# Setting up the attention's two small products in 64-row tiles instead of block-diagonal copies

## The chip, the cores and the metric

The kernel runs on one core of a Trainium2 chip. The metric is the time of one launch on the device in microseconds (us); below a microsecond, times are also given in ns. The core's engines run side by side and wait for each other through semaphores: TensorE (PE in the profile, its weight loads PEld), VectorE (DVE), ScalarE (ACT), GpSimd (POOL), and SyncE (SP), which here issues DMAs. A name with a q (SPq, PEq) is an engine's sequencer.

## The reference

x has 4 batches of 1024 tokens of width 256, and the context has 4 batches of 77 tokens of width 192. Two layers follow each other, each a cross-attention and a feed-forward part (a mixture of experts), both added to x. What the change touches is the attention, with 8 heads in the first layer and 16 in the second, all of width 64:

```python
q = (x @ Wq).reshape(B, Nq, HEADS, DIM_HEAD)
k = (context @ Wk).reshape(B, context.shape[1], HEADS, DIM_HEAD)
v = (context @ Wv).reshape(B, context.shape[1], HEADS, DIM_HEAD)
sim = jnp.einsum('bihd,bjhd->bhij', q, k) * SCALE
attn = jax.nn.softmax(sim, axis=-1)
out = jnp.einsum('bhij,bjhd->bihd', attn, v)
return out.reshape(B, Nq, HEADS * DIM_HEAD) @ Wo + bo
```

x in it is the layer norm of x, SCALE is 1/8, and everything is float32.

## The kernel before

**Algebra.** As a batch has only 77 context tokens, q is never made. For each head h the kernel makes G_h = SCALE * Wq_h K_h^T (256 x 77) and V'_h = V_h Wo_h (77 x 256), so that the scores of a tile of 128 tokens are xn G and its output is P V'. Eight heads are treated together: G has 2 row blocks (kd) of 128 x 616 and V' has 616 rows, held in 5 chunks of 128. G, V', xn^T and P^T are each kept as a rounded part and a remainder (hi and lo), and a product is made of hi*hi, lo*hi and hi*lo. G and V' themselves are made in full float32, of which each matmul leaves two records in the trace.

**Passes and steps.** attention_phase runs once per layer (a0, a1). A pass is one batch and one group of 8 heads: 4 passes in a0, 8 in a1. A pass has 8 units, one per tile of 128 tokens. In step s TensorE does, in this order: the transposes of a normalised tile of x (prep, L460; in a1 only in the passes of a batch's first group), the 12 matmuls of the scores of unit s (L482), one setup use, the 5 transposes of the probabilities of unit s-2 (L492), and the 15 matmuls with V' of unit s-3 (attend, L502). ScalarE normalises x (L330), copies PSUM out (hi of the prep L527, hi of the setup L267 and L270, P^T twice, L541 and L542) and takes the exponential (L535). VectorE takes the maximum (L583), subtracts it (L590), sums (L595), takes the reciprocal (L600), adds to the residual (L608), takes statistics of x, and makes the lo parts (prep L572, setup L275 and L280). GpSimd multiplies the exponentials by the reciprocal (L674, in place), makes the lo part of P^T (L679), and in a0 and in a batch's first group in a1 adds the bias (L686).

**The order** is written out by hand: each engine's list of work is a loop over s, and semaphores with counts tie them. A wait in the list holds up all that stands behind it on that engine.

**The setup.** K^T and V^T lie with two heads in 128 partitions (head 2r in rows 0 to 63, head 2r+1 in rows 64 to 127), and so do Wq^T and Wo. To use all 128 rows for a pair, K^T of a pair is laid out block-diagonally in kdiag (128 rows, 2 x 77 columns, the off-diagonal blocks zero), and V^T likewise in vdiag, at offsets that let one load of 128 columns take the piece of a chunk of V' that a pair contributes:

```python
pe.matmul(bank[:, bass.ts(k, 2 * NC)], wqT[:, g * GP + pair, bass.ts(kd, P)],
          kdiag[:, q % 2, pair, :, :].rearrange("p o j -> p (o j)"), start=True, stop=True)
pe.matmul(bank[:, bass.ts(c - c0, D)], vdiag[:, h * PW + c * P:h * PW + c * P + P],
          wo[:, g * GP + h, :], start=(h == inside[0]), stop=(h == inside[-1]))
```

ScalarE places the blocks (place_k L286, place_v L292), GpSimd zeroes both tensors once per layer (L445, L446). A pass needs 4 uses for G (one per kd and half, 2 matmuls each) and 3 for V' (3, 4 and 1 matmuls). For pass 0 of a layer the block in front of the steps makes them (the head of the layer); for pass q+1 they stand one by one in steps 0 to 6 of pass q, all in PSUM bank 7, which they share with the prep. The head of a0 also makes K^T and V^T of both layers (L364): 8 projections for a0, then 8 of a1's K^T ahead of the setup and 8 of a1's V^T between the setup uses, 7 of these uses taking one or two each. A projection is 4 records.

## Time and profile before

| what | us |
|---|---|
| median of 3 runs (1134.9 to 1135.77) | 1135.07 |
| the profiled execution: its own time | 1131.16 |
| the profiled execution: its span | 1129.4 |
| granted TensorE clock, mean over the span | 0.948 of full |
| TensorE busy | 995.9 (88%) |
| VectorE busy | 754.9 (67%) |
| ScalarE busy | 545.5 (48%) |
| GpSimd busy | 533.3 (47%) |

The profile is of one execution, 3.91 us below the median of the timed runs. Its span runs from the first to the last instruction; 1.76 us of its own time lie outside. The layers follow each other: a0 runs from 0 to about 206 us, its feed-forward part to about 618, a1 to about 958, and the last feed-forward part to the end. Busy time of an engine is the time in which it had an instruction; TensorE at work is not yet TensorE at full speed, as its clock has two levels, 1.2 and 2.4 GHz, and the granted clock tells which share of full speed a stretch had.

### The profile page before, as it was taken

Reading aid. Unit: us, or ns where it says so; the run is one execution under the profiler, and the core shown is the slowest. Engines: PE = TensorE matmul, PEld = TensorE weight load, DVE = VectorE, ACT = ScalarE, POOL = GpSimd, SP = SyncE. Lnnn points to the kernel's source line nnn. Section 1 sums busy time; section 2 is a strip of 40 time slices with the busy share of each in tenths; the row PEclk is TensorE's granted clock in tenths of the full one; section 3 lists DMA queues with packets and bytes.
Section 4 is the critical chain, followed back from the end, with each engine's and each line's share of the span. In section 5 each row is a group of like instructions: output and inputs, shape, how many; then the busy total and the mean of one; then the engine's idle time right before and its main releaser. Section 6 shows DMA issues by size and latency. Waiting matters only on the chain. (4 is left out here: it accounts for less than half of the span.)

```text
span 1129.4 us, 18851 instructions
## 1 busy us (share of the span) xinstructions
PE 995.9 (88%) x6856; PEld 918.8 (81%) x6856; DVE 754.9 (67%) x1613; ACT 545.5 (48%) x1144; POOL 533.3 (47%) x478
## 2 busy tenths in 40 slices
PE   6899999659999999999998699999999997447772
PEld 4688999537899999999998699999999996137772
DVE  2289878675676666766744477877777776557661
ACT  3466666233343343333421555756666653337561
POOL 2067778693010011002000266765766676567884
PEclk8899999869999999999999899999999999859897
DMA  9000000040210202202100000000000002946774
GB/s 285 1 1 2 1 1 1 2 149 1 75 50 27 75 1 75 74 0 74 56 21 1 8 1 1 1 1 1 1 1 1 1 1 71 325 126 149 174 156 45
DMA packets 49442, 57.63 MB, mean 51 GB/s; under 512 B 5000, under 2 KB 45520, under 8 KB 49360
## 3 DMA queue, kind: packets, MB, share of 16 engines
q1 hardware_dynamic: 43216, 48.15, 13.5%
q0 software_dynamic: 6144, 8.39, 4.5%
q8 instruction: 51, 0.84, 0.3%
q14 instruction: 31, 0.25, 0.1%
HBM read 43.95 MB, written 12.58 MB: 50 GB/s over the span
## 5 line engine op out<-in xcount | busy, mean ns | idle before, releaser
L1032 ACT ACTIVATE f0.hid<-banks,f0.b 128x512 f32<-128x512 f32 x128 | 88.4, 690 | 230.1 <-PE banks L909 225.9
L926 PE MATMUL banks<-f0.w_hi,f0.h_hi 128*128 128x256 f32 x512 | 146.2, 286 | 0.0
L926 PE MATMUL banks<-f0.w_hi,f0.h_lo 128*128 128x256 f32 x512 | 142.8, 279 | 0.0
L926 PE MATMUL banks<-f0.w_lo,f0.h_hi 128*128 128x256 f32 x512 | 142.5, 278 | 0.0
L679 POOL TENSOR_TENSOR a1.pT_lo<-a1.pT,a1.pT_hi 128x640 fp32r<-128x640 f32 x64 | 100.5, 1571 | 84.3 <-ACT a1.pT L542 84.3
L1117 DVE CAST f0.h_hi<-f0.hid 128x512 fp32r<-128x512 f32 x128 | 56.3, 440 | 122.6 <-ACT f0.hid L1032 122.4
L91 POOL TENSOR_TENSOR wait_carry<-one 128x1 f32<-128x1 f32 x35 | 7.8, 224 | 270.8 <-DVE f0.xn L1098 148.3
L909 PE MATMUL banks<-f0.xT_hi,f0.w_hi 128*128 128x512 f32 x256 | 101.3, 396 | 8.5 <-DVE f0.w_lo L1111 8.5
L909 PE MATMUL banks<-f0.xT_hi,f0.w_lo 128*128 128x512 f32 x256 | 101.8, 398 | 0.0
L909 PE MATMUL banks<-f0.xT_lo,f0.w_hi 128*128 128x512 f32 x256 | 101.6, 397 | 0.0
L926 PEld LDWEIGHTS banks<-f0.w_hi,f0.h_hi 128*128 128x128 f32 x512 | 96.7, 189 | 5.3 <-issue 1.1
L926 PEld LDWEIGHTS banks<-f0.w_hi,f0.h_lo 128*128 128x128 f32 x512 | 97.0, 190 | 3.9
L502 PE MATMUL banks<-a1.v_hi,a1.pT_hi 128*128 128x256 f32 x320 | 95.6, 299 | 1.9 <-POOL a1.pT_lo L679 1.9
L926 PEld LDWEIGHTS banks<-f0.w_lo,f0.h_hi 128*128 128x128 f32 x512 | 96.6, 189 | 0.0
L1119 DVE TENSOR_TENSOR f0.h_lo<-f0.hid,f0.h_hi 128x512 fp32r<-128x512 f32 x128 | 90.4, 706 | 4.4
L502 PE MATMUL banks<-a1.v_lo,a1.pT_hi 128*128 128x256 f32 x320 | 90.4, 282 | 0.0
L502 PE MATMUL banks<-a1.v_hi,a1.pT_lo 128*128 128x256 f32 x320 | 90.3, 282 | 0.0
L674 POOL TENSOR_TENSOR a1.ex<-a1.ex,a1.rc 128x616 f32<-128x616 f32 x64 | 77.9, 1218 | 21.9 <-DVE a1.rc L600 20.2
L482 PE MATMUL banks<-a1.g_hi,a1.xT_hi 128*128 128x308 f32 x256 | 81.5, 318 | 0.0
L482 PE MATMUL banks<-a1.g_hi,a1.xT_lo 128*128 128x308 f32 x256 | 78.4, 306 | 0.0
L482 PE MATMUL banks<-a1.g_lo,a1.xT_hi 128*128 128x308 f32 x256 | 78.0, 305 | 0.0
L1712 POOL DMA_INDIRECT out<-f1.yo,f1.rows x32 | 55.5, 1734 | 21.2 <-issue 7.6
(254 smaller groups left out, 3107.1 us busy)
## 6 DMA issues: line engine op xcount, KB each, us to landing
stage<-f_w SPq DMA_DIRECT2D x16, 1024.0 KB, 6.3
stage<-f_w SPq DMA_DIRECT2D x48, 256.0 KB, 4.0
x_res<-x_in SPq DMA_DIRECT2D x4, 1024.0 KB, 11.0
xn_rows<-f1.xn SPq DMA_DIRECT2D x4, 1024.0 KB, 5.6
out<-x_res SPq DMA_DIRECT2D x4, 1024.0 KB, 10.2
stage<-a_wqT SPq DMA_DIRECT2D x1, 1024.0 KB, 6.7
stage<-a_wo SPq DMA_DIRECT2D x1, 1024.0 KB, 9.0
a0.w_next<-a_wk SPq DMA_DIRECT2D x1, 768.0 KB, 7.8
```

The source lines that it names most:

```text
L91: ins = engine.tensor_tensor(spare, self.one[:], self.one[:], ALU.mult)
L482: mm = pe.matmul(score_bank[u % 2][:, half, :], xt[:, kd, bass.ts(t, P)], gm[:, p, kd, bass.ts(half, HALF)], start=(i == 0), stop=(i == 3 ...
L502: mm = pe.matmul(av_bank[:, 0:D], pt[:, u % 2, bass.ts(c, P)], vm[:, p, c, :], start=(i == 0), stop=(i == 3 * NCH - 1))
L674: pool.tensor_tensor(e3, e3, rc[:, u % 2, :].unsqueeze(2).to_broadcast([P, GH, NC]), ALU.mult).then_inc(mul_done, 1)
L679: pool.tensor_tensor(pT_lo[:, u % 2, :], pT[:, u % 2, :], pT_hi[:, u % 2, :].bitcast(F32), ALU.subtract).then_inc(pT_lo_done, 1)
L909: mm = pe.matmul(h_bank[i % 2][:], w1_of(wt, j, kd, f), xt[:, kd, bass.ts(c, CHK)], start=(n == 0), stop=(n == 3 * KD - 1))
L926: mm = pe.matmul(y_of(i, t), ht[:, i % RING, bass.ts(t, P)], w2_of(wt, j, f), start=(f == 0 and n == 0 and t % 2 == 0), stop=(f == FT - 1 ...
L1032: act.activation(hid[:, i % 2, :], h_bank[i % 2][:], ACT.Gelu, bias=b1[:, j, f:f + 1]).then_inc(gelu_done, 1)
L1117: dve.tensor_copy(h_hi[:, i % RING, :], hid[:, i % 2, :]).then_inc(h_hi_done, 1)
L1119: dve.tensor_tensor(h_lo[:, i % RING, :], hid[:, i % 2, :], h_hi[:, i % RING, :].bitcast(F32), ALU.subtract).then_inc(h_lo_done, 1)
L1712: pool.indirect_dma_start(y_out.rearrange("b s d -> (b s) d"), bass.IndirectOffsetOnAxis(ap=rows[:, q, e:e + 1], axis=0), yo[:, e % R, q, ...
```

## The change

**G in row tiles.** kdiag is gone. For each kd one use makes all 8 heads: for each of the 4 pairs, head 2r from rows 0 to 63 of TensorE and head 2r+1 from rows 64 to 127, as two matmuls of 64 rows by 128 columns with 77 moved columns, straight from K^T, each parity into a PSUM bank of its own. ScalarE and VectorE split the two banks with one instruction each (616 columns). SCALE is applied when K^T is copied out of PSUM.

**V' in tiles.** The 616 rows of V' are ordered anew: chunks 0 to 3 hold the first 64 context tokens of a pair's two heads, chunk 4 holds the last 13 of all 8 heads, each in 16 rows. A chunk of 0 to 3 is two matmuls, each in a 64 x 64 tile ((0, 0) and (64, 64)), straight from V^T. Chunk 4 is 4 matmuls, one per pair, in column tiles of 32, out of vtail, a small tensor that ScalarE fills (64 x 4 x 13, twice a pass) and GpSimd zeroes (128 x 128). The setup has 5 uses: G in steps 0 and 2 (banks 6 and 7), V' in steps 4, 5 and 6 (bank 6).

**The probabilities** must stand in the new order too: GpSimd's multiplication is now two instructions (128 x 512 and 128 x 8 x 13), no longer in place, from ex into a new ring en of 2 buffers. ex has 4 buffers in a0 and 3 in a1. The transposes read en, chunk 4 first, which goes into unused columns of a score bank; ScalarE copies it first (two instructions), then bank 4 (two instructions). P^T so needs one bank for itself instead of two.

**New waits.** The transposes of unit s-2 also wait for the subtraction of unit s-1; the scores of unit s also wait for the tail copies of unit s-3; the multiplication waits for the transposes two units back; the subtraction waits for a multiplication instead of for transposes.

The core of the diff:

```diff
+        FULL = NCH - 1
+
+        def tail_bank(u):
+            return pr.bank[2 * ((u + 1) % 2) + 1][:, HALF:HALF + P]
...
+
+        V_USES = [range(0, 2), range(2, 4), range(4, 5)]
+        SETUP = KD + len(V_USES)
+        MISC = (6, 7)
+        SETUP_STEPS = (0, 2, 4, 5, 6)
...
+        FIRST = [(("setup", 0, 0), (4, 5)), (("setup", 0, 1), (6, 7)), (("setup", 0, 2), (0,)), (("setup", 0, 3), (1,)),
+                 (("setup", 0, 4), (4,)), (("prep", 0), (3,)), (("prep", 1), (2,))]
+        assert len(FIRST) == SETUP + AHEAD
+        last_of, at = {}, 0
...
-
-        def setup(pe, bank, q, j):
-            g = q % groups
-            if j < 2 * KD:
-                kd, half = divmod(j, 2)
-                for k in range(GP // 2):
-                    pair = half * GP // 2 + k
-                    mm = pe.matmul(bank[:, bass.ts(k, 2 * NC)], wqT[:, g * GP + pair, bass.ts(kd, P)],
-                                   kdiag[:, q % 2, pair, :, :].rearrange("p o j -> p (o j)"), start=True, stop=True)
-            else:
-                c0, m = V_USES[j - 2 * KD]
-                for c in range(c0, c0 + m):
-                    inside = [h for h in range(GP) if h * 2 * NC < (c + 1) * P and (h + 1) * 2 * NC > c * P]
-                    for h in inside:
-                        mm = pe.matmul(bank[:, bass.ts(c - c0, D)], vdiag[:, h * PW + c * P:h * PW + c * P + P],
-                                       wo[:, g * GP + h, :], start=(h == inside[0]), stop=(h == inside[-1]))
...
+        def setup(pe, banks, q, j):
+
+            b, g = q // groups, q % groups
+            if j < KD:
+                for r in range(GP):
+                    for odd in range(2):
+                        rows = slice(DH * odd, DH * odd + DH)
+                        mm = pe.matmul(pr.bank[banks[odd]][:, bass.ts(r, NC)], wqT[rows, g * GP + r, bass.ts(j, P)],
+                                       kT[rows, g * GP + r, bass.ts(b, NC)], start=True, stop=True)
+                return mm
+            bank = pr.bank[banks[0]]
+            for c in V_USES[j - KD]:
+                at = bass.ts(c % 2, D)
+                if c < FULL:
+                    for odd in range(2):
+                        rows = slice(DH * odd, DH * odd + DH)
+                        mm = pe.matmul(bank[rows, at], vT[rows, g * GP + c, b * NC:b * NC + DH], wo[rows, g * GP + c, :],
+                                       start=True, stop=True)
+                else:
+                    for r in range(GP):
+                        mm = pe.matmul(bank[r * TAILS:(r + 1) * TAILS, at], vtail[:, r, :], wo[:, g * GP + r, :],
+                                       start=True, stop=True)
             return mm
 
...
-        def place_k(act, q, odd):
-            b, g = q // groups, q % groups
-            lo = DH * odd
-            act.activation(kdiag[lo:lo + DH, q % 2, :, odd, :], kT[lo:lo + DH, g * GP:(g + 1) * GP, bass.ts(b, NC)],
-                           ACT.Copy).then_inc(kdiag_ready, 1)
```

and how the two banks are split:

```diff
+        def setup_hi(act, banks, q, j):
+            if j < KD:
+                return act.activation(g_by_parity(g_hi, q, j), by_parity(banks), ACT.Copy)
+            c = V_USES[j - KD]
+            return act.activation(v_hi[:, q % 2, c[0]:c[-1] + 1, :].rearrange("p c d -> p (c d)"),
+                                  pr.bank[banks[0]][:, 0:len(c) * D], ACT.Copy)
+
+        def setup_lo(dve, banks, q, j):
+            if j < KD:
+                return dve.tensor_tensor(g_by_parity(g_lo, q, j), by_parity(banks), g_by_parity(g_hi, q, j).bitcast(F32),
+                                         ALU.subtract)
+            c = V_USES[j - KD]
+            part = (slice(None), q % 2, slice(c[0], c[-1] + 1), slice(None))
+            return dve.tensor_tensor(v_lo[part].rearrange("p c d -> p (c d)"), pr.bank[banks[0]][:, 0:len(c) * D],
+                                     v_hi[part].bitcast(F32).rearrange("p c d -> p (c d)"), ALU.subtract)
```

```diff
-                    if j == 0:
-                        pe.wait_ge(kdiag_ready, 2)
-                    if j == 2 * KD:
-                        pe.wait_ge(vdiag_ready, 2)
+                    if j == 0 and load:
+                        pe.wait_ge(proj_copied, OWN)
                     if j == SETUP - 1:
-                        pe.wait_ge(misc_free, 1)
-                    setup(pe, FIRST_BANK[j], 0, j).then_inc(misc_written, 1)
+                        pe.wait_ge(vtail_ready, 2)
+                    reach(pe, misc_free, FIRST_USES[j][3])
+                    setup(pe, FIRST_USES[j][2], 0, j).then_inc(misc_written, 1)
...
-                act.wait_ge(diag_zeroed, 1)
-                for odd in range(2):
-                    place_k(act, 0, odd)
-                act.wait_ge(diag_zeroed, 2)
+                act.wait_ge(tail_zeroed, 1)
                 for odd in range(2):
                     place_v(act, 0, odd)
-                for odd in range(2):
-                    place_k(act, 1, odd)
...
-                pool.memset(kdiag[:], 0.0).then_inc(diag_zeroed, 1)
-                pool.memset(vdiag[:], 0.0).then_inc(diag_zeroed, 1)
+                pool.memset(vtail[:], 0.0).then_inc(tail_zeroed, 1)
```

```diff
             def scores(u):
                 _, _, p, t = place(u)
                 reach(pe, sub_done, u - 1)
+                reach(pe, tail_copied, u - 2)
                 pe.wait_ge(misc_free, used_before(u))
...
             def probs_transpose(u):
                 pe.wait_ge(mul_done, u + 1)
+                pe.wait_ge(sub_done, min(u + 2, UNITS))
                 reach(pe, pT_copied, u)
-                for c in range(NCH):
-                    bk = probT_bank[c // CPB]
-                    mm = pe.transpose(bk[:, bass.ts(c % CPB, P)], ex[:, u % ER, bass.ts(c, P)], pr.ident[:])
+                now = en[:, u % 2, :]
+                pe.transpose(tail_bank(u), now[:, bass.ts(FULL, P)], pr.ident[:])
+                for c in range(FULL):
+                    mm = pe.transpose(probT_bank[:, bass.ts(c, P)], now[:, bass.ts(c, P)], pr.ident[:])
                 mm.then_inc(tr_done, 1)
...
                 act.wait_ge(tr_done, u + 1)
                 reach(act, av_done, u - 1)
                 for dst in (pT_hi, pT):
-                    act.activation(dst[:, u % 2, 0:CPB * P], probT_bank[0][:], ACT.Copy)
-                    ins = act.activation(dst[:, u % 2, CPB * P:PW], probT_bank[1][:, 0:PW - CPB * P], ACT.Copy)
+                    ins = act.activation(dst[:, u % 2, FULL * P:PW], tail_bank(u), ACT.Copy)
+                ins.then_inc(tail_copied, 1)
+                for dst in (pT_hi, pT):
+                    ins = act.activation(dst[:, u % 2, 0:FULL * P], probT_bank[:], ACT.Copy)
                 ins.then_inc(pT_copied, 1)
...
             def score_sub(u):
                 dve.wait_ge(max_done, u + 1)
-                reach(dve, tr_done, u + 1 - ER)
+                reach(dve, mul_done, u + 1 - ER)
                 m = mx[:, u % 2, :].rearrange("p (a h) -> p a h", a=2).unsqueeze(3).to_broadcast([P, 2, GH // 2, NC])
...
             def normalise_probs(u):
                 pool.wait_ge(rec_done, u + 1)
-                e3 = ex[:, u % ER, 0:GW].rearrange("p (h j) -> p h j", h=GH)
-                pool.tensor_tensor(e3, e3, rc[:, u % 2, :].unsqueeze(2).to_broadcast([P, GH, NC]),
-                                   ALU.mult).then_inc(mul_done, 1)
+                reach(pool, tr_done, u - 1)
+                e3 = ex[:, u % ER, :].rearrange("p (h j) -> p h j", h=GH)
+                now = en[:, u % 2, :]
+                for lo, hi, width, part in ((0, DH, DH, now[:, 0:GH * DH]), (DH, NC, TAILS // 2, now[:, GH * DH:PW])):
+                    ins = pool.tensor_tensor(part.rearrange("p (h j) -> p h j", j=width)[:, :, 0:hi - lo], e3[:, :, lo:hi],
+                                             rc[:, u % 2, :].unsqueeze(2).to_broadcast([P, GH, hi - lo]), ALU.mult)
+                ins.then_inc(mul_done, 1)
```

Where instructions move, per engine, line by line of its program (columns: number in the engine's program, line, operation, out<-in, size, count).

ScalarE in the head of a0, before; kT and vT are the projections' copies, the place copies stand between them:

```order
2 L400 ACTIVATE kT<-banks 128x308 x4
3 L400 ACTIVATE vT<-banks 128x308 x4
4 L286 ACTIVATE a0.kdiag<-kT 64x4x77 x2
5 L292 ACTIVATE a0.vdiag<-vT 64x4x77 x2
6 L286 ACTIVATE a0.kdiag<-kT 64x4x77 x2
7 L400 ACTIVATE kT<-banks 128x308 x8
8 L267 ACTIVATE a0.g_hi<-banks 128x308
9 L400 ACTIVATE vT<-banks 128x308
10 L267 ACTIVATE a0.g_hi<-banks 128x308
```

and now:

```order
2 L424 ACTIVATE kT<-banks 128x308 x4
3 L424 ACTIVATE vT<-banks 128x308 x4
4 L316 ACTIVATE a0.vtail<-vT 64x4x13 x2
5 L424 ACTIVATE kT<-banks 128x308 x8
6 L299 ACTIVATE a0.g_hi<-banks 128x2x4x77
7 L424 ACTIVATE vT<-banks 128x308
8 L299 ACTIVATE a0.g_hi<-banks 128x2x4x77
```

Six place copies stood ahead of the copies of a1's K^T (kdiag and vdiag of pass 0 and kdiag of pass 1, two each); now two small ones stand there.

TensorE in the head of a1, before, from the end of the feed-forward part to the first prep:

```order
2800 L734 UNCONDITIONAL_BRANCH
2801 L360 UNCONDITIONAL_BRANCH
2802 L253 MATMUL banks<-a1.kdiag,stage 128x154 x8
2803 L260 MATMUL banks<-stage,a1.vdiag 128x256 x8
2804 L333 UNCONDITIONAL_BRANCH
2805 L456 UNCONDITIONAL_BRANCH
2806 L460 MATMUL banks<-ident,a1.xn 128x128 x6
```

and now:

```order
2822 L760 UNCONDITIONAL_BRANCH
2823 L385 UNCONDITIONAL_BRANCH
2824 L280 MATMUL banks<-kT,stage 128x77 x16
2825 L289 MATMUL banks<-stage,vT 64x256 x8
2826 L293 MATMUL banks<-stage,a1.vtail 32x256 x4
2827 L358 UNCONDITIONAL_BRANCH
2828 L474 UNCONDITIONAL_BRANCH
2829 L478 MATMUL banks<-ident,a1.xn 128x128 x6
```

16 matmuls of 128 rows have become 16 of 64 rows by 128 columns, 8 of 64 by 64, and 4 in column tiles of 32.

GpSimd in the first steps of a0, before (the bias, the multiplication, the lo part of P^T):

```order
17 L686 TENSOR_TENSOR x_res<-x_res,a0.bo 128x256 x3
18 L674 TENSOR_TENSOR a0.ex<-a0.ex,a0.rc 128x616
19 L686 TENSOR_TENSOR x_res<-x_res,a0.bo 128x256
20 L674 TENSOR_TENSOR a0.ex<-a0.ex,a0.rc 128x616
21 L679 TENSOR_TENSOR a0.pT_lo<-a0.pT,a0.pT_hi 128x640
22 L686 TENSOR_TENSOR x_res<-x_res,a0.bo 128x256
23 L674 TENSOR_TENSOR a0.ex<-a0.ex,a0.rc 128x616
24 L679 TENSOR_TENSOR a0.pT_lo<-a0.pT,a0.pT_hi 128x640
```

and now:

```order
16 L712 TENSOR_TENSOR x_res<-x_res,a0.bo 128x256 x3
17 L699 TENSOR_TENSOR a0.en<-a0.ex,a0.rc 128x512
18 L699 TENSOR_TENSOR a0.en<-a0.ex,a0.rc 128x8x13
19 L712 TENSOR_TENSOR x_res<-x_res,a0.bo 128x256
20 L699 TENSOR_TENSOR a0.en<-a0.ex,a0.rc 128x512
21 L699 TENSOR_TENSOR a0.en<-a0.ex,a0.rc 128x8x13
22 L705 TENSOR_TENSOR a0.pT_lo<-a0.pT,a0.pT_hi 128x640
```

The multiplication is two instructions where it was one; the order around it is the same.

## Rows read from the trace of the kernel before

**Rows 1.** Windows, one pass each of a1 and a0 (columns named in the first row).

```profile
core 0: us, PE busy (x) PEld busy (x) DVE busy (x) ACT busy (x) POOL busy (x), PEclk, DMA share, GB/s
829.11:867.50 38.39, 38.39 (x296) 37.83 (x295) 28.46 (x53) 24.07 (x58) 24.76 (x19) 1.00 0.01 1
...
132.60:172.16 39.56, 39.56 (x307) 39.00 (x306) 32.24 (x73) 27.16 (x66) 29.29 (x26) 1.00 0.01 1
```

**Rows 2.** Timeline of TensorE in a1: start, length, engine, line, operation, count.

```profile
801.41 0.69 PE L253 MATMUL banks<-a1.kdiag,stage 128*128 128x154 f32 x4
801.94 0.71 PE L492 MATMUL banks<-ident,a1.ex 128*128 128x128 f32 x5
...
810.96 1.46 PE L260 MATMUL banks<-stage,a1.vdiag 128*128 128x256 f32 x6
812.25 0.71 PE L492 MATMUL banks<-ident,a1.ex 128*128 128x128 f32 x5
```

**Rows 3.** Timeline of TensorE in the last feed-forward part, column tiles.

```profile
958.65 1.91 PE L1446 MATMUL banks<-f1.xT,choice_wg 128*32 128x512 f32 x8
960.49 2.24 PE L1511 MATMUL banks<-ident,f1.xn 128*128 128x128 f32 x16
```

**Rows 4.** Timeline, TensorE's weight loads around matmuls of 8 columns.

```profile
279.23 1.31 PEld L961 LDWEIGHTS banks<-f0.gate,f0.meanT 128*128 128x128 f32 x11
```

**Rows 5.** Timeline of TensorE in the head of a0.

```profile
17.27 2.24 PE L364 MATMUL banks<-a0.ctxT,a0.w_next 96*128 96x308 f32 x8
21.32 9.87 PE L364 MATMUL banks<-a0.ctxT,a0.w_next 96*128 96x308 f32 x24 [1.81 <-ACT kT L400]
31.02 0.69 PE L253 MATMUL banks<-a0.kdiag,stage 128*128 128x154 f32 x4
...
47.91 0.63 PE L460 MATMUL banks<-ident,a0.xn 128*128 128x128 f32 x4 [2.86 <-PEq L333]
```

**Rows 6.** Timeline of ScalarE in the head of a0.

```profile
17.93 0.94 ACT L286 ACTIVATE a0.kdiag<-kT 64x308 f32<-64x308 f32 x2
...
20.84 0.74 ACT L400 ACTIVATE kT<-banks 128x308 f32<-128x308 f32 x2
...
45.54 0.94 ACT L292 ACTIVATE a0.vdiag<-vT 64x308 f32<-64x308 f32 x2
```

**Rows 7.** Windows in the heads of a0 and a1, columns as in rows 1.

```profile
22.00:26.00 4.00, 4.00 (x9) 2.64 (x8) 1.11 (x12) 0.65 (x2) 1.84 (x2) 0.50 1.10 348
26.00:31.00 5.00, 5.00 (x16) 3.50 (x15) 0.00 (x0) 1.49 (x4) 0.00 (x0) 0.78 0.41 128
...
622.00:625.50 3.50, 3.15 (x12) 3.18 (x13) 0.00 (x0) 1.69 (x5) 1.95 (x2) 0.52 0.23 37
```

**Rows 8.** Timeline of the head of a1, three engines.

```profile
620.10 1.12 POOL L445 MEMSET a1.kdiag<- 128x1232 f32 x1 [53.88 <-POOLq L734]
...
621.26 0.94 ACT L286 ACTIVATE a1.kdiag<-kT 64x308 f32<-64x308 f32 x2 [6.52 <-POOL a1.kdiag L445]
...
622.35 3.91 PE L253 MATMUL banks<-a1.kdiag,stage 128*128 128x154 f32 x16 [4.23 <-ACT a1.kdiag L286]
626.09 3.61 PE L260 MATMUL banks<-stage,a1.vdiag 128*128 128x256 f32 x16
632.57 1.08 PE L460 MATMUL banks<-ident,a1.xn 128*128 128x128 f32 x4 [2.87 <-PEq L333]
```

**Rows 9.** Timeline of TensorE, waits for VectorE in a0.

```profile
56.00 0.41 PE L460 MATMUL banks<-ident,a0.xn 128*128 128x128 f32 x2 [1.12 <-DVE a0.g_lo L275]
...
97.96 0.79 PE L253 MATMUL banks<-a0.kdiag,stage 128*128 128x154 f32 x4 [1.23 <-DVE a0.xT_lo L572]
```

**Rows 10.** Timeline of GpSimd in a0.

```profile
186.29 0.73 POOL L686 TENSOR_TENSOR x_res<-x_res,a0.bo 128x256 f32<-128x256 f32 x1
187.15 1.22 POOL L674 TENSOR_TENSOR a0.ex<-a0.ex,a0.rc 128x616 f32<-128x616 f32 x1
189.05 1.56 POOL L679 TENSOR_TENSOR a0.pT_lo<-a0.pT,a0.pT_hi 128x640 fp32r<-128x640 f32 x1 [0.69 <-ACT a0.pT L542]
```

**Rows 11.** Timeline of VectorE in a1.

```profile
807.37 0.48 DVE L275 SCALAR_TENSOR_TENSOR a1.g_lo<-banks,a1.g_hi 128x308 fp32r<-128x308 f32 x1 [0.19 <-ACT a1.g_hi L267]
807.77 0.79 DVE L590 TENSOR_TENSOR a1.ex<-banks,a1.mx 128x616 f32<-128x616 f32 x1
```

129 lines of the change are left out of this document (58 added, 71 removed).

## The prediction, as it went on record

> **What bounds the kernel now.** I read the windows first, one per pass, to see which engine has no idle time. In a1 TensorE is busy in 38.39 of 38.39 us at full clock, and VectorE has 28.46, GpSimd 24.76 and ScalarE 24.07; in a0 it is the same with 39.56, 32.24, 29.29 and 27.16 [rows 1]. So in the steady state of both attentions only TensorE's own time counts, and everything moved between the other engines is free as long as it fits in the gaps. Then I read TensorE's timeline for what a setup use costs [rows 2], and the heads of a0 and a1 engine by engine, since there TensorE does wait: 1.81 us for a kT copy, 2.86 before the first prep [rows 5], and in a1 4.23 for kdiag [rows 8]. Last come the places where it waits for VectorE [rows 9], and GpSimd's gaps [rows 10]. Three places can change the time: the heads, the setup uses, and the first steps.
>
> **Head of a0: -6.2.** ScalarE places three pairs of blocks from 17.93 to 20.84 (.94 a pair), and only then copies kT; TensorE stops for 1.81 us, because its next projection wants the bank [rows 5, 6]. Right after it the granted clock is .50, then .78 [rows 7]. The two projections at 17.27 take 2.24 less an overlap, about 1.03 each (that is full clock: 4 records of .26); the six from 21.32 to 31.02 take 9.70. Now two copies of 52 elements a row stand where six of 308 stood; I take .5 us for the pair, an estimate. Then ScalarE is free at about 18.4, when the first projection ends, and the chain of eight runs on: 17.27 + 8 x 1.03 = 25.5 instead of 31.02, -5.5. All depends on whether the clock stays up. After that setup and a1's V^T projections alternate as before (8 projections, now over 5 uses), -.2 by the uses' lengths below. From the last projection to the prep ScalarE stands in the way with the placing (.94, now .5) ahead of xn: -.45. First prep at about 41.7 instead of 47.91 [rows 5, 6]. If the clock falls all the same, wait and placing go and the slow stretch stays: 1.81 + .2 + .45 = -2.5; that is the bound. The x and weight loads end before 31 us (DMA share 0.41 in the last window of rows 7), and the new setup needs none of the late ones.
>
> **Head of a1: -3.8.** GpSimd's memset of kdiag starts at 620.10 and takes 1.12, ScalarE's placing starts at 621.26, TensorE at 622.35 [rows 8]. G now needs nothing but kT and the weights, both there long ago, so TensorE starts at about 620.2. It then has 5.3 us of setup (2 x 1.18 + 2.28 + .71, below) where it had 7.35 (622.35 to 629.70), of which the first 16 records took 3.74 at a clock of .52 [rows 7, 8]; at the rows 2 rate they would take 16 x .133 = 2.1, so the clock costs 1.6. With 2.87 less .45 behind it the prep comes at 620.2 + 5.3 + 2.4 = 627.9, -4.6 if the clock is full; with the same loss -3.0. I take the middle, since TensorE has been idle for less long but idle it was.
>
> **The setup uses: -.25 per pass, -2.5 in all.** Of the twelve passes ten make a next one's G and V' (3 in a0, 7 in a1). Before: a G use is 801.94 - 801.41 = .53, four per pass; a V' record is (812.25 - 810.96) / 6 = .215, 16 per pass. That is 2.12 + 3.44 = 5.56 [rows 2]. Now G is 2 uses of 16 records with 77 columns. The moved columns alone want half of a record's .133, .065. But each record has its own load of 128 columns, and 11 loads take 1.31: with .19 for the last, .112 each [rows 4]. If the two row tiles work side by side, a pair costs the longer, .112, and a use 8 x .112 = .90. V' is 4 chunks of 2 tiles, 4 pairs of records per use at .215 = .86, twice, and the tail 4 matmuls in 4 column tiles, 2 x .215 = .43. That tiles work side by side the trace shows for column tiles of 32: 8 records of 512 columns take 960.49 - 958.65 = 1.84, where one after another they would take 8 x .43 = 3.44 and in pairs 1.72 [rows 3]. The missing .12 is what entering or leaving such a stretch costs; I take .14 at each end, .28 per use. Then G is 2 x 1.18, V' 2 x 1.14, the tail .71: 5.35 against 5.56, rounded to -.25 with the one uneven use gone. Low end: G at .065 and .12 per use, 3.8 per pass, -18 in all. High end: no two tiles together, G 2 x 16 x .112, V' 16 x .215, tail 8 x .215, with the .28: about 10 per pass, +45. The forecast leans on rows 3, the nearest rows, though they are column tiles.
>
> The Trainium skill ("TensorEngine Tiling (Array Packing)", key properties of the tiling modes) says that a change of tiling mode drains TensorE; rows 3 agree with the missing .12. Were a change free, each of the 50 uses would lose its .28 and the sum below would be 14 us lower. It also says ("TensorE: Matmul & The Clock Gate", LDWEIGHTS) that a load's time goes by its columns, so that 64 rows take as long to load as 128. That speaks against G in halves: it has twice the loads of before, and gains only if two of them overlap.
>
> **First steps: +2.0.** In the first steps of a layer TensorE still waits for the lo part of G, 1.12 [rows 9], as the attend matmuls don't yet cover it. A G use now splits 616 columns, .31 more on VectorE (.79 for a 616-wide instruction, .48 for a 308-wide one [rows 11]) and about as much on ScalarE, and takes .65 more on TensorE, in two steps; the two steps that lose theirs win only part of it back, as VectorE then sets their pace. I take +1.0 per layer, between -1 and +2.5.
>
> **VectorE's late steps: -.7.** At 97.96 and once more 6.3 us later TensorE waits 1.23 for the prep's lo part, because VectorE takes statistics of a later batch there [rows 9]. One of these steps has no G use now, the other a longer one. Between -1.5 and 0.
>
> **What is hidden.** GpSimd: 616 columns take 1.22 and 256 take .73 [rows 10], so 1.35 ns an element: 512 take 1.08, 104 take .53, the pair 1.6 (bounds 1.3 and 2.4, if the short rows of 13 go slower). GpSimd idles .69 of a step where it is fullest, in a0 with the bias [rows 10], so up to 1.9 nothing waits; behind the multiplication stand the lo part of P^T and the attend matmuls that want it. VectorE's memset of en (1280 columns) takes about what kdiag's 1232 took on GpSimd, 1.12 [rows 8], at the start, where VectorE waits for x. The new wait of the transposes for the next unit's subtraction: it ends at 807.77 + .79 = 808.56, the transposes come at 812.25 [rows 2, 11]. The wait of the scores for the tail copies has 15 attend matmuls in front of it; were it uncovered, each .1 us would cost 96 x .1 = 9.6. ScalarE's and VectorE's G instruction is one wide for two narrow, a gain for both outside the first steps.
>
> **Sum** from the profiled execution: -6.2 - 3.8 - 2.5 + 2.0 - .7 = -11.2, 1131.16 to about 1120.0. The median of the runs is 3.91 higher, so 1135.07 - 11.2 = 1123.9, about 1124.
>
> **The rivals.**
> (a) Row tiles take turns. Rows 3 show column tiles only; if the loads go one by one, G costs 16 x .112 more than half of that: .9 more per use, 20 uses less those that waits swallow, +17 in all: 1141. If no two tiles run together, +45 less what the heads give: near 1158 with parts of it hidden. Both are slower than 1135; it decides from about .55 us more per G use. For it: twice the loads. Against it: rows 3. Chance .15.
> (b) The clock in the heads falls anyway: a0 gives 2.5 and a1 2.9 instead of 6.2 and 3.8, 1128.5. For it: in a1 TensorE stands idle before the setup in any case. Chance .16.
> (c) GpSimd's pair costs 1.9 to 2.4: in the steps with bias GpSimd becomes the bound, some 17 to 25 steps x .5 to .7 = +12, 1136. For it: rows of 13 elements. Chance .05.
> (d) Changing modes is nearly free, or pairs of G go at .065: the uses give 10 to 18 instead of 2.5, 1113. Chance .09. By the first page named above it would not be free.
> (e) The change runs as before in time, since its gain in the heads is caught by another wait (a load or the statistics of batch 0): 1133 to 1137. VectorE is idle from 26 us on [rows 7], which speaks against it. Chance .03.
> The forecast itself has .52, with 1118 to 1131 as its own range.
>
> **How the numbers follow.** What a measurement of this kernel can tell is about 0.2%, 2.3 us: faster is below 1132.8, slower above 1137.3. Faster are the forecast, (b) and (d) almost whole, .76; same is (e) and half of (c) and edges, .07; slower (a) and the rest of (c), .17. The range 1112 to 1141 leaves out the far half of (a) and what (d) has below it.
>
> **What would show it.** The first prep of a0 at 41 to 43, with a granted clock near 1 from 18 to 31, or not; the one of a1 at 627.5 to 629.5. In the steady state of a1: from the first G record to the transposes 1.1 to 1.3 (over 1.8 is rival a, under .9 rival d), V' 1.1 to 1.2, the tail .7; a pass of 38.1 instead of 38.39. GpSimd's pair 1.5 to 1.7. No wait of the scores for ScalarE's tail copies, none of the transposes for VectorE. Wrong would be any such wait in the steady steps, or a pass longer than before.

## The result, and the profile after

The changed kernel takes 1124.0 us (median of 4 runs, 1118.94 to 1124.6), the kernel before 1134.99 beside it. The ratio is 0.9899, its interval 0.988 to 0.9918: faster, by 11.0 us or 1.0%. A second series of 6 runs gave 1125.04 against 1134.39, ratio 0.9916 (0.9898 to 0.9934), 9.4 us. The forecast was 1124.

The two profiled executions tell where it came from. This table is worked out from TensorE's timelines, from the start of the first score matmul of a unit to that of another; it is the backbone of all that follows, so the later experiments stand in the same columns further down.

| stretch | before | after | difference |
|---|---|---|---|
| start to the first scores of a0 | 50.42 | 44.60 | -5.82 |
| a0 pass 0 | 39.59 | 40.04 | +.45 |
| a0 pass 1 | 42.58 | 43.67 | +1.09 |
| a0 passes 2 and 3, to the last scores | 69.15 | 69.06 | -.09 |
| to the last matmul of the first feed-forward part | 416.09 | 415.27 | -.82 |
| from there to the first scores of a1 | 17.48 | 14.55 | -2.93 |
| a1 pass 0 | 38.91 | 40.88 | +1.97 |
| a1 passes 1 to 6 | 232.32 | 230.05 | -2.27 |
| a1 pass 7, to the last scores | 28.26 | 27.95 | -.31 |
| the rest | 194.59 | 196.23 | +1.64 |
| span | 1129.4 | 1122.3 | -7.1 |

The attention's stretches give -7.9. A second trace of the changed kernel ("after, again" in the table at the end) gives -8.1 against the same trace before, but divides it otherwise. The two feed-forward stretches have the same code in both kernels. In the 13 profiles of this study, whatever the kernel, the first one lies between 415.2 and 422.2 and the last one between 191.6 and 197.1, so the -.8 and the +1.6 say nothing. The profiled execution before (1131.16) stood 3.91 under the median of the first three runs, the one after (1124.07) at its median: that is why the medians differ by more than the spans. What the 11.0 has beyond the 7.9 can't be placed from one trace each.

The page, its first line: TensorE's busy time has hardly moved (995.9 before), weight loads are down by 22 us, and GpSimd has 12 us more (533.3 before).

```profile
PE 995.1 (89%) x7144; PEld 896.3 (80%) x7144; DVE 753.5 (67%) x1589; ACT 528.2 (47%) x1096; POOL 545.2 (49%) x572
```

**The head of a0.** TensorE's timeline in the changed kernel (start, length, engine, line, out<-in):

```profile
17.39 8.46 PE L389 MATMUL banks<-a0.ctxT,a0.w_next 96*128 96x308 f32 x32
25.77 1.12 PE L280 MATMUL banks<-kT,stage 64*128 64x77 f32 x16
26.82 1.30 PE L389 MATMUL banks<-a0.ctxT,a0.w_next 96*128 96x308 f32 x4
...
42.24 1.09 PE L478 MATMUL banks<-ident,a0.xn 128*128 128x128 f32 x4 [2.43 <-PEq L358]
```

and the granted clock there, in the windows:

```profile
18.00:22.00 4.00, 4.00 (x17) 2.95 (x16) 2.09 (x7) 2.06 (x7) 0.89 (x2) 1.00 1.06 257
22.00:26.00 4.00, 4.00 (x19) 2.70 (x19) 1.58 (x13) 1.56 (x5) 1.84 (x2) 1.00 1.10 346
26.00:31.00 5.00, 5.00 (x43) 3.83 (x42) 1.60 (x2) 2.54 (x5) 0.00 (x0) 1.00 0.45 140
```

Where [rows 5] had eight projections in two pieces with 1.81 us idle between them, they now stand in one row of 8.46, and where [rows 7] had a granted clock of 0.50 and 0.78 it is 1.00. The first prep comes at 42.24 instead of 47.91, and the wait ahead of it is 2.43 instead of 2.86. A G use takes from 25.77 to 26.82, 1.05 us.

How much of this is the clock's differs between executions. Two later experiments leave this head of the kernel before as it was, and in their traces the same wait of 1.81 was followed by a shorter slow stretch. In the one with another bank, the timeline and the windows:

```profile
22.32 8.18 PE L364 MATMUL banks<-a0.ctxT,a0.w_next 96*128 96x308 f32 x24 [1.81 <-ACT kT L400]
```

```profile
22.00:26.00 4.00, 3.68 (x8) 2.56 (x9) 1.52 (x13) 1.01 (x3) 1.84 (x2) 0.60 1.10 340
26.00:31.00 5.00, 5.00 (x22) 3.72 (x21) 0.00 (x0) 2.13 (x5) 0.00 (x0) 0.98 0.45 141
```

From the first of a1's K^T projections to the first prep it is 30.64 in the profile before, 28.95 in each of these two, and 24.86 in eight of the nine traces of the new order (25.87 in the ninth, whose G uses are slower by an edit). So the head of a0 gains 5.8 beside one execution and 4.1 beside two others. The rest of the difference between the first scores' times is when these projections start, 17.3 to 19.9 us.

**The head of a1**, the timelines of GpSimd and TensorE:

```profile
614.90 0.20 POOL L464 MEMSET a1.vtail<- 128x128 f32 x1 [53.89 <-POOLq L760]
...
614.94 3.56 PE L280 MATMUL banks<-kT,stage 64*128 64x77 f32 x32 [2.02 <-PEq L760]
618.42 3.67 PE L289 MATMUL banks<-stage,vT 64*64 64x256 f32 x16
622.02 0.64 PE L293 MATMUL banks<-stage,a1.vtail 128*32 128x256 f32 x8
...
625.08 0.83 PE L478 MATMUL banks<-ident,a1.xn 128*128 128x128 f32 x4 [2.42 <-PEq L358]
```

and the granted clock there, in the windows:

```profile
618.00:624.00 6.00, 4.66 (x29) 2.13 (x28) 2.85 (x5) 3.07 (x7) 0.00 (x0) 0.67 0.04 4
```

TensorE waits 2.02 us where it waited 4.23 [rows 8]. But the 32 records of G take 3.56 us against 2 x 1.05 in the head of a0: the granted clock is 0.50 from just behind the start of the setup to 622. In the second trace of the changed kernel it fell later, and G takes 2.01:

```profile
618.52 2.01 PE L280 MATMUL banks<-kT,stage 64*128 64x77 f32 x32 [2.02 <-PEq L760]
```

The setup takes 7.7 us in the first trace and 6.1 in the second, behind the same wait.

**The steady state.** Two passes of a1, as windows, and behind them TensorE's timeline at a G use:

```profile
782.74:821.43 38.69, 38.69 (x325) 36.13 (x324) 30.46 (x65) 23.61 (x58) 28.26 (x32) 1.00 0.00 1
821.43:859.42 37.99, 37.99 (x321) 35.45 (x319) 28.43 (x51) 22.70 (x54) 25.92 (x27) 1.00 0.01 2
```

and the timeline:

```profile
794.26 1.12 PE L280 MATMUL banks<-kT,stage 64*128 64x77 f32 x16
795.31 0.33 PE L512 MATMUL banks<-ident,a1.en 128*128 128x128 f32 x1
```

TensorE has no idle time in either, as before; a pass without the bias takes 37.99 where it took 38.39 [rows 1], 1% less. GpSimd's two instructions, grouped by form (count, busy us, mean ns, idle time before them):

```profile
L699 POOL TENSOR_TENSOR a0.en<-a0.ex,a0.rc 128x512 f32<-128x512 f32 x32 | 33.8, 1056 | 16.6 <-DVE a0.rc L622 15.1
...
L699 POOL TENSOR_TENSOR a0.en<-a0.ex,a0.rc 128x104 f32<-128x104 f32 x32 | 11.9, 370 | 0.0
```

The pair is 1.43 us where one took 1.22 [rows 10].

**Where it lost.** The step with a G use in which VectorE takes the statistics of batch 3, in TensorE's timeline:

```profile
98.95 1.33 PE L280 MATMUL banks<-kT,stage 64*128 64x77 f32 x16 [1.98 <-DVE a0.xT_lo L594]
100.21 0.48 PE L512 MATMUL banks<-ident,a0.en 128*128 128x128 f32 x1
100.48 1.06 PE L514 MATMUL banks<-ident,a0.en 128*128 128x128 f32 x4
```

and the granted clock there, in the windows:

```profile
98.00:100.00 2.00, 1.05 (x16) 1.05 (x16) 1.97 (x7) 0.00 (x0) 1.87 (x3) 0.93 0.00 0
100.00:102.00 2.00, 2.00 (x13) 1.86 (x12) 1.46 (x3) 1.11 (x4) 1.29 (x2) 0.50 0.00 0
```

Before, TensorE waited 1.23 in each of two steps [rows 9] and the clock stayed at 1.00. Now the two waits are one of 1.98, and behind it the granted clock is 0.50: four transposes take 1.06 where they take 0.60 in other steps. That step has 9.04 us, where the other step of pass 1 with a G use has 5.44.

### The profile page after: what moved, and what is told of

It reads as the page before. It is cut to its first block and busy times, and to the rows that moved or that the text cites. A ratio compares the mean times of both kernels' runs of the same rounds, so it can differ in the third digit from the quotient of the medians.

```text
span 1122.3 us, 19535 instructions
## 1 busy us (share of the span) xinstructions
PE 995.1 (89%) x7144; PEld 896.3 (80%) x7144; DVE 753.5 (67%) x1589; ACT 528.2 (47%) x1096; POOL 545.2 (49%) x572
## 5 line engine op out<-in xcount | busy, mean ns | idle before, releaser
L699 POOL TENSOR_TENSOR a1.en<-a1.ex,a1.rc 128x512 f32<-128x512 f32 (+1 forms) x128 | 88.3, 710 | 21.2 <-DVE a1.rc L622 17.8
L1738 POOL DMA_INDIRECT out<-f1.yo,f1.rows x32 | 57.9, 1809 | 19.9 <-issue 7.3
## 6 DMA issues: line engine op xcount, KB each, us to landing
x_res<-x_in SPq DMA_DIRECT2D x4, 1024.0 KB, 11.2
```

The lines of the kernel that those rows point to most:

```text
L699: ins = pool.tensor_tensor(part.rearrange("p (h j) -> p h j", j=width)[:, :, 0:hi - lo], e3[:, :, lo:hi], rc[:, u % 2, :].unsqueeze(2).to_ ...
L1738: pool.indirect_dma_start(y_out.rearrange("b s d -> (b s) d"), bass.IndirectOffsetOnAxis(ap=rows[:, q, e:e + 1], axis=0), yo[:, e % R, q, ...
```

## The experiments

Each time stands beside runs of the kernel before on the same chip at the same time. Their median was 1133.38 for the first four experiments (order of issue, placings, late steps, bank), 1134.39 for the next four (the changed kernel again, one multiplication, two strips, the better version) and 1134.04 for the last three (a strip in a1, a multiplication per head, the better version with a strip).

### Do the two row tiles work side by side?

```diff
-                for r in range(GP):
-                    for odd in range(2):
+                for odd in range(2):
+                    for r in range(GP):
                         rows = slice(DH * odd, DH * odd + DH)
```

> The changed kernel, but a G use makes the four heads of rows 0 to 63 first and then the four of rows 64 to 127, so that neighbours in TensorE's order stand in the same row tile. Theory A (two row tiles work side by side only when neighbours stand in different ones; each load of 128 columns takes .112 us in its own tile): a G use goes from 8 x .112 + .15 = 1.05 to about 16 x .112 + .15 = 1.95, +.9 in 20 steady uses and four of the heads, so +18 to +21 us, 1142 to 1145. Theory B (the order doesn't matter, the tiles run ahead of each other by themselves): no change, 1124.

Measured: 1136.72, ratio 1.0032 (1.0007 to 1.0057): with the order alone the whole gain is gone. A G use in its head:

```profile
27.59 1.62 PE L280 MATMUL banks<-kT,stage 64*128 64x77 f32 x16
29.15 1.04 PE L389 MATMUL banks<-a0.ctxT,a0.w_next 96*128 96x308 f32 x3
```

It takes 29.15 - 27.59 = 1.56, +.50 against 1.05, and a step with a G use in a1 5.69 instead of 5.19. Neither theory's number came. Theory A's kind is right: in one row tile the records follow .112 apart, in the trace's single events, as the 128-column loads of [rows 4] do. But the first tile's last records and the second tile's first ones overlapped by about four, so that .5 was lost and not .9. The order of issue is worth 24 x .5 = 12 us here. In the medians the difference is 13 to 14: 3.3 above the kernel before instead of 9.4 to 11.0 below it.

This trace shows one thing more. The late wait of pass 1 is there as in the changed kernel, 1.99 us, but the granted clock stays at 1.00 behind it:

```profile
103.55 1.62 PE L280 MATMUL banks<-kT,stage 64*128 64x77 f32 x16 [1.99 <-DVE a0.xT_lo L594]
```

```profile
104.00:106.00 2.00, 2.00 (x22) 1.92 (x22) 1.13 (x4) 0.79 (x2) 1.76 (x4) 1.00 0.00 0
```

That step takes 8.00 us, although its G use is .5 longer, and 9.04 in the changed kernel. So the fall of the clock cost the changed kernel 1.5 there (9.04 + .5 - 8.00), beside the 1.98 of the wait, and the length of the wait alone didn't decide whether it fell.

### Was it ScalarE's placing that let the clock fall?

The kernel before, with the placings behind the copies:

```diff
-                for odd in range(2):
-                    place_v(act, 0, odd)
-                for odd in range(2):
-                    place_k(act, 1, odd)
                 if load:
                     for m in next_of_setup(-1):
...
                     setup_hi(act, FIRST_BANK[j], 0, j).then_inc(misc_hi, 1)
+                    if j == 0:
+                        for odd in range(2):
+                            place_v(act, 0, odd)
+                    if j == 3:
+                        for odd in range(2):
+                            place_k(act, 1, odd)
```

> The kernel before, with one edit in the head of a0: ScalarE places vdiag of pass 0 and kdiag of pass 1 behind the first setup copies instead of ahead of the copies of a1's K^T. Theory A (the three pairs of placings made TensorE wait 1.81 us, and that wait let the granted clock fall): no wait at 19.5, the clock stays at 1.00 from 18 to 31 us, the first G record comes at about 25.6 to 26.6 instead of 31.0, the first prep 4.5 to 5.5 us earlier, and the median is about 1130. Theory B (the clock falls in that stretch anyway): only the wait goes, the clock is still near .5 from 22 to 26, about 1.8 us earlier, 1133.

Measured: 1130.41, ratio 0.9972 (0.9957 to 0.9988). TensorE's timeline:

```profile
19.77 8.60 PE L364 MATMUL banks<-a0.ctxT,a0.w_next 96*128 96x308 f32 x32
28.20 0.69 PE L253 MATMUL banks<-a0.kdiag,stage 128*128 128x154 f32 x4
...
45.09 1.02 PE L462 MATMUL banks<-ident,a0.xn 128*128 128x128 f32 x4 [2.85 <-PEq L333]
```

and the granted clock there, in the windows:

```profile
22.00:26.00 4.00, 4.00 (x17) 2.96 (x17) 3.04 (x18) 1.71 (x4) 0.81 (x1) 1.00 1.09 325
```

Theory A. The projections began 2.5 us later in this execution than in [rows 5] (19.77 against 17.27, which hangs on the loads), so the absolute times asked for didn't come; but from there to the first prep it is 25.32 where it was 30.64, -5.3, with the clock at 1.00; beside the 28.95 of the two other traces it is -3.6. The median fell by 3.0, within 1.4 and 4.9 by the interval. So about a third of the change's 9.4 to 11.0, at most half, needs neither row tiles nor the new order of V'. The text of the expectation is wrong in one point: the edit stands in code that both layers run, so that it moved the placings in the head of a1 too. There the head took 18.32 and the first pass 40.07, against 18.22 and 39.12, and 18.10 and 39.04, in the two traces that leave the head alone; whether the edit costs that .9 or the clock did isn't shown.

### What do the first steps wait for?

```diff
-        SETUP_STEPS = (0, 2, 4, 5, 6)
+        def setup_steps(q):
+            return (3, 4, 5, 6, 7) if q == 0 or load and q == 1 else (0, 2, 4, 5, 6)
```

> The changed kernel, but in pass 0 of each layer and in pass 1 of a0 the five setup uses stand in steps 3 to 7 instead of 0, 2, 4, 5, 6. Theory A (the first steps lose time because TensorE waits for the wide lo part of G where no attend matmuls cover it, and the longer wait lets the clock fall; in pass 1 of a0 it meets VectorE's statistics): pass 0 of a0 goes from 40.0 to about 37.5, pass 1 from 43.7 to about 41.5, pass 0 of a1 from 40.9 to about 38, in all -6 to -8, median 1116 to 1118. Theory B (VectorE's own work sets the pace of these steps whatever stands in them): less than 2 us, 1122 to 1124.

Measured: 1120.28, ratio 0.9883 (0.986 to 0.9907), between what the two theories asked. Pass 0 of a0 has 40.91 (+.9), pass 1 41.79 (-1.9), pass 0 of a1 40.14 (-.7). The first three steps shrank to 3.53, 3.38 and 4.07 us, and then the fourth took 8.63. Its G use in TensorE's timeline:

```profile
60.13 1.12 PE L281 MATMUL banks<-kT,stage 64*128 64x77 f32 x16 [1.55 <-DVE a0.xT_lo L595]
61.35 0.99 PE L515 MATMUL banks<-ident,a0.en 128*128 128x128 f32 x4
```

and the granted clock there, in the windows:

```profile
62.00:64.00 2.00, 2.00 (x11) 2.00 (x10) 1.98 (x4) 1.63 (x5) 0.60 (x3) 0.50 0.00 0
```

So a wait that is taken away comes back elsewhere: VectorE has its own work to do in each step, TensorE runs ahead of it and waits in one place instead of another, here because a G use takes the prep's bank 7, and here it pays in clock too. What is left of the gain hangs on that clock. The better version below has the same late uses in pass 0 of a1, and in its trace the clock stays up behind a wait of 1.59: the fourth step takes 7.06 instead of 8.60 and the pass 38.62. With one more strip in a0 the same code waits 1.55, the clock falls, and the pass takes 40.14 as here. First this wait with the clock up, then the one with the clock down, each with the window behind it:

```profile
639.51 1.12 PE L281 MATMUL banks<-kT,stage 64*128 64x77 f32 x16 [1.59 <-DVE a1.xT_lo L595]
```

```profile
642.00:644.00 2.00, 2.00 (x19) 2.00 (x18) 1.60 (x5) 1.78 (x4) 1.13 (x1) 1.00 0.03 8
```

```profile
640.27 1.20 PE L283 MATMUL banks<-kT,stage 64*128 64x77 f32 x16 [1.55 <-DVE a1.xT_lo L597]
```

```profile
642.00:644.00 2.00, 2.00 (x11) 2.00 (x10) 1.78 (x3) 1.44 (x5) 0.60 (x2) 0.50 0.00 0
```

The +.9 in pass 0 of a0 can't be read as a loss: that pass takes 40.0 in some executions of the new order and 41.3 to 41.4 in others whose edits don't touch its setup steps (table at the end). For pass 1 of a0 theory A holds.

### Where does the faster attend come from?

Not in the forecast: the 15 attend matmuls. One set of a bare step of a1, from its first record to the next scores, 908.26 to 910.09, 1.83 us; in the kernel before, 916.79 to 918.67, 1.88. First after, then before:

```profile
908.26 0.36 PE L524 MATMUL banks<-a1.v_hi,a1.pT_hi 128*128 128x256 f32 x1
...
910.09 0.30 PE L502 MATMUL banks<-a1.g_hi,a1.xT_hi 128*128 128x308 f32 x1
```

```profile
916.79 0.36 PE L502 MATMUL banks<-a1.v_hi,a1.pT_hi 128*128 128x256 f32 x1
...
918.67 0.31 PE L482 MATMUL banks<-a1.g_hi,a1.xT_hi 128*128 128x308 f32 x1
```

Three runs looked for it. First the PSUM bank, in the kernel before:

```diff
-        probT_bank = [pr.bank[4], pr.bank[5]]
-        av_bank, misc_bank = pr.bank[6], pr.bank[7]
+        probT_bank = [pr.bank[4], pr.bank[6]]
+        av_bank, misc_bank = pr.bank[5], pr.bank[7]
```

> The kernel before, with the attend matmuls written to PSUM bank 5 and the fifth transposed chunk to bank 6, the other way round than it has them. In the steady steps of the changed kernel 15 attend matmuls take 1.830 us where they took 1.877 before, .047 x 96 = 4.5 us that the prediction didn't have. Theory A (it is the bank: bank 5 instead of 6): attend goes to 1.83 here too, and the median falls by about 4 to 1131. Theory B (it isn't the bank, but where P^T or V' lie in SBUF, or what runs beside it): attend stays at 1.877, 1135.

Measured: 1134.98, ratio 1.0012 (0.9997 to 1.0027), attend at 1.875. It isn't the bank. Then the place in SBUF, still the kernel before:

```diff
+        sb("pad_g", [P, 8])
         g_hi = sb("g_hi", [P, 2, KD, GW], F32R)
...
+        sb("pad_p", [P, 8])
         pT = sb("pT", [P, 2, PW])
```

> The kernel before, with 8 unused float32 columns allocated ahead of g_hi and 8 ahead of pT, nothing else. In the changed kernel the tensors V' stands in moved by 32 bytes modulo 64 in both layers, those of P^T by 32 in a0 only, and 15 attend matmuls take 1.862 us in a0 and 1.830 in a1 where both took 1.875 to 1.885; the bank was not the reason. Theory A (the place in SBUF modulo 64 sets it, V' and P^T in the places of the changed kernel's a1 give 1.830): attend goes to 1.830 in both layers, 96 x .047 = 4.5 us, median 4 us below the kernel before. Theory B (not the address: what the other engines read and write beside the attend matmuls): 1.875 as before and no change.

Measured: 1133.72, ratio 0.9998 (0.9979 to 1.0018), attend at 1.857 in both layers. Two empty strips of 32 bytes moved the pace, but not to 1.830; what that is worth, about 1.7 us by 96 steps of .018, is less than the interval of the medians can show. The other direction, in the changed kernel:

```diff
+        if not load:
+            sb("pad_p", [P, 8])
         en = sb("en", [P, 2, PW])
```

> The changed kernel with 8 unused float32 columns allocated ahead of en in a1 only, so that P^T there stands as it does in a0, 32 bytes further. Theory A (where P^T stands sets the pace of the attend matmuls): the 15 of them in a1 go from 1.830 to about 1.862, those in a0 stay at 1.862, a bare step of a1 from 3.99 to about 4.02, 64 steps x .032 = +2 us. Theory B (a0 and a1 differ by something else, as the ring of three buffers of ex): 1.830 in a1 as before.

Measured: 1126.35, ratio 0.9932 (0.9917 to 0.9947). In a1 attend is 1.874 instead of 1.830, all six bare steps of the last pass are 4.03 or 4.04 instead of 3.99, passes 1 to 6 take 231.55 instead of 230.05, and the attend matmuls of a0 stay at 1.86. The profiled execution (1136.57) was 10.2 above the median, with 422.2 instead of 415.3 in the first feed-forward part, so only its steady steps are used here.

```profile
927.68 0.36 PE L526 MATMUL banks<-a1.v_hi,a1.pT_hi 128*128 128x256 f32 x1
...
929.55 0.31 PE L504 MATMUL banks<-a1.g_hi,a1.xT_hi 128*128 128x308 f32 x1
```

So where tensors lie in SBUF sets the pace of these matmuls, within 2.5%. Of what they read the strip moved P^T alone, but also the tensors allocated behind it, so that P^T is the likely one and not the only one. That the smaller ex and vtail moved it by chance to a good place in a1 is an inference from this. Which places are good isn't settled: equal remainders modulo 64 bytes gave 1.830 in one kernel and 1.857 in another, and the strip put ahead of en in a0 (last experiment below) made it 1.881 there and not 1.830.

### Is GpSimd's second instruction hidden, and how far?

One multiplication, without the new order:

```diff
-                for lo, hi, width, part in ((0, DH, DH, now[:, 0:GH * DH]), (DH, NC, TAILS // 2, now[:, GH * DH:PW])):
-                    ins = pool.tensor_tensor(part.rearrange("p (h j) -> p h j", j=width)[:, :, 0:hi - lo], e3[:, :, lo:hi],
-                                             rc[:, u % 2, :].unsqueeze(2).to_broadcast([P, GH, hi - lo]), ALU.mult)
+                ins = pool.tensor_tensor(now[:, 0:GW].rearrange("p (h j) -> p h j", j=NC), e3,
+                                         rc[:, u % 2, :].unsqueeze(2).to_broadcast([P, GH, NC]), ALU.mult)
```

> The changed kernel, but GpSimd multiplies all 616 columns in one instruction and leaves the order of the probabilities as it was, so that the attend matmuls take rows of V' that don't belong to them; the output is left wrong and only the time counts. Theory A (GpSimd's second instruction is hidden everywhere): GpSimd's busy time falls by 96 x (1.42 - 1.22) = 19 us and the span doesn't move, within .5 us outside the last feed-forward part. Theory B (in the first steps TensorE's transposes wait for the pair, .4 us seen once in a0): pass 0 of a0 and a1 are .2 to .6 us shorter.

Measured: 1123.62, ratio 0.9913 (0.9889 to 0.9938), beside 1125.04 and 0.9916 for the changed kernel in the same series. GpSimd's busy time is 525.8 instead of 545.2. Passes 2 of a0 and 1 to 6 of a1 are the same to .01 us; the first passes differ by -.2 to +1.4, and the +1.4 is that of pass 0 of a0, which takes 41.4 also in the kernel whose only edit is in a1. Theory A. Then a slower one, nine instructions instead of two:

```diff
+                for h in range(GH):
+                    pool.tensor_tensor(now[:, h * DH:(h + 1) * DH].rearrange("p (h j) -> p h j", j=DH), e3[:, h:h + 1, 0:DH],
+                                       rc[:, u % 2, h:h + 1].unsqueeze(2).to_broadcast([P, 1, DH]), ALU.mult)
```

> The changed kernel, with the first of GpSimd's two multiplications (128 x 512) cut into eight of 128 x 64, one per head. Theory A (GpSimd has room for about .5 us more than the measured 1.42 per step where it also adds the bias, and more where it doesn't): eight small ones take .2 to .3 each, the multiplication 2.0 to 2.7 in all, and in the steps with bias (a period of 4.25) GpSimd becomes the bound once it needs .73 + 1.57 + more than 1.95; those steps grow to the sum of the three, and nothing else moves; +0 to +15 us. Theory B (the transposes wait for the multiplication directly, with no room): every step grows by what the multiplication grows, .6 to 1.3 x 96 = +60 to +120.

Measured: 1133.06, ratio 0.9992 (0.9977 to 1.0006). GpSimd's timeline in pass 3 of a0:

```profile
186.41 0.73 POOL L715 TENSOR_TENSOR x_res<-x_res,a0.bo 128x256 f32<-128x256 f32 x1
187.10 2.04 POOL L699 TENSOR_TENSOR a0.en<-a0.ex,a0.rc 128x64 f32<-128x64 f32 x8
189.10 0.37 POOL L701 TENSOR_TENSOR a0.en<-a0.ex,a0.rc 128x104 f32<-128x104 f32 x1
189.43 1.56 POOL L708 TENSOR_TENSOR a0.pT_lo<-a0.pT,a0.pT_hi 128x640 fp32r<-128x640 f32 x1
190.94 0.73 POOL L715 TENSOR_TENSOR x_res<-x_res,a0.bo 128x256 f32<-128x256 f32 x1
```

From bias to bias it is 190.94 - 186.41 = 4.53, with no gap: GpSimd is the bound. The steps of that pass take 4.52 to 4.58 where they took 4.25, one of them 6.01, pass 1 takes 46.2 instead of 43.7, and the steps of a1 without bias keep 3.99 but for one. Theory A, and the ceiling is where the sum of the three reaches the period. By how the time splits the loss is +3.2 in pass 3, +2.5 in pass 1 and +.9 in the last of a1, and the rest the first steps and the spread.

### A version that beats both

First the changed kernel again, as the measure:

> The changed kernel without an edit, as the measure for the others of this call, and to see which stretches differ from one profiled execution to the next. Attention and first feed-forward part should repeat within .3 us each but for the heads, whose start hangs on when the loads land; what varies by 1 to 3 us should be the last feed-forward part. About 1121 to 1124.

Measured: 1125.04. Its stretches: 46.10 to the first scores, passes of a0 39.97, 43.68, 39.59, head of a1 13.00 instead of 14.55, a1 40.79 and 230.05. Then:

```diff
-        SETUP_STEPS = (0, 2, 4, 5, 6)
+        def setup_steps(q):
+            return (3, 4, 5, 6, 7) if (q == 1 if load else q == 0) else (0, 2, 4, 5, 6)
...
-                    if s == NT + b - LATE:
+                    if s == (NT + 5 if b > LATE else NT):
                         take_mean(dve, b)
```

(the second edit also at GpSimd's take_rstd).

> The changed kernel with the setup uses in steps 3 to 7 in pass 1 of a0 and pass 0 of a1 only, and VectorE's and GpSimd's mean and rstd of batch 3 taken in step 13 instead of 9. The run with late steps gave -1.9 in pass 1 of a0, -.7 in pass 0 of a1 and +.9 in pass 0 of a0. Theory A (two bursts of VectorE one right behind the other, 2.5 us each, are what TensorE waits for in pass 1 of a0; apart each hides part of itself): pass 1 of a0 43.7 to about 40.8, pass 0 of a1 -.7, together -3 to -4 against the changed kernel in this call. Theory B (VectorE has no room for a burst anywhere): only the -1.9 and -.7, about -2.5.

Measured: 1118.68, ratio 0.9862 (0.9843 to 0.9882), 6.4 us below the changed kernel beside it and 15.7 below the kernel before. Pass 1 of a0 takes 40.13 instead of 43.68 (-3.5), as theory A asked and more; the late uses alone gave 41.79, so the moved statistics give 1.7 of it. Pass 0 of a1 takes 38.62 instead of 40.79 (-2.2), but in the trace of the next version, with the same code there, 40.14 (-.7): the difference is the clock, as shown above. TensorE's waits in pass 1 of a0 (84 us on), in this kernel and then in the changed one (engine, line, waited for, us in total, times, longest):

```profile
PE banks L525 <- DVE x_res L631: 0.4, 1, 0.4
```

```profile
PE banks L280 <- DVE a0.xT_lo L594: 2.0, 1, 2.0
PE banks L524 <- DVE x_res L630: 0.5, 1, 0.5
```

The 2.0 is gone, and with it the clock's fall, which had cost 1.5 beside the wait. With the strip ahead of en in a0 added (`sb("pad_p", [P, 8])` if load):

> The version with the late setup uses and the later statistics (1118.7 in its call), with the 8 unused columns ahead of en in a0, so that P^T stands there as in a1. Theory A: attend in a0 goes from 1.862 to 1.830, 32 x .032 = -1 us, about 1117.7. Theory B: no change, 1118.7.

Measured: 1120.7, ratio 0.9891 (0.9873 to 0.9909). Attend in a0 is 1.881 instead of 1.860, slower, which is .7 us in 32 steps; the version without it has the lowest median and ratio of the study, though the two intervals overlap a little.

The same columns for the runs that matter (us, from their profiled executions):

| | to first scores | a0 p0 | p1 | p2 | head of a1 | a1 p0 | p1 to 6 | the rest |
|---|---|---|---|---|---|---|---|---|
| before | 50.42 | 39.59 | 42.58 | 39.57 | 17.48 | 38.91 | 232.32 | 194.59 |
| before, placings late | 47.78 | 39.56 | 42.58 | 39.57 | 18.32 | 40.07 | 232.32 | 196.60 |
| before, bank 5 | 49.98 | 39.20 | 42.58 | 39.57 | 18.22 | 39.12 | 232.32 | 193.45 |
| before, two strips | 51.09 | 39.38 | 42.50 | 39.62 | 18.10 | 39.04 | 231.88 | 196.06 |
| after | 44.60 | 40.04 | 43.67 | 39.59 | 14.55 | 40.88 | 230.05 | 196.23 |
| after, again | 46.10 | 39.97 | 43.68 | 39.59 | 13.00 | 40.79 | 230.05 | 195.70 |
| even then odd | 47.43 | 41.30 | 43.15 | 40.52 | 15.07 | 42.08 | 236.14 | 191.62 |
| steps late | 45.64 | 40.91 | 41.79 | 39.58 | 14.42 | 40.14 | 230.06 | 191.68 |
| one multiplication | 45.69 | 41.35 | 43.49 | 39.59 | 14.67 | 40.69 | 230.05 | 192.11 |
| per head | 46.87 | 41.27 | 46.21 | 39.67 | 14.50 | 40.68 | 230.29 | 194.61 |
| a strip in a1 | 46.11 | 41.41 | 43.67 | 39.59 | 14.51 | 40.87 | 231.55 | 197.09 |
| best | 45.24 | 40.05 | 40.13 | 39.83 | 13.04 | 38.62 | 230.06 | 194.05 |
| best, a strip in a0 | 46.45 | 40.05 | 40.20 | 39.81 | 14.50 | 40.14 | 230.06 | 192.92 |

## Why the prediction was right, and where its steps were not

The time came (1124.0 for 1124), but that it came so closely is luck. The sum of -11.2 put the profiled execution at 1120.0, and it took 1124.07; the attention's stretches give -7.9 (-8.1 in the second trace). The median moved by 11.0 (9.4 in the second series) because the profiled execution before happened to stand 3.91 under its median and the one after at its own. Within the sum all five terms came out worse in these two traces than forecast, one of them with the other sign, and a gain that it didn't have, the attend matmuls, made up for part of that. What was right is where the gain lies: in the two heads, with little from the setup uses. Step by step:

- **Head of a0, -6.2.** Held beside the trace that it was read from: -5.7 at the first prep, -5.8 at the first scores. That the clock hung on the one wait is shown by the placings alone, -5.3 of it. Beside the two other traces with this head, whose slow stretch was shorter, the gain is 4.1: the slow stretch in [rows 7] was a long one, and the forecast took its length as given.
- **Head of a1, -3.8.** -2.3 at the first prep, the point that the sum used, outside its bounds of 3.0 to 4.6; -2.9 at the first scores. TensorE starts 2.3 us after the feed-forward part's last matmul began, as forecast (it was 4.5). The setup however takes 7.7 us (614.94 to 622.66) and not 5.3: at a low clock for nearly all of it, it lost 2.4, more than the 1.6 that was read from before. By the sum's own point the term was mis-sized by 1.5. In the second trace the setup takes 6.1, and the gain beside the same trace before is 3.9 at the prep and 4.5 at the first scores, so the forecast's 3.8 lies between the two executions.
- **The setup uses, -.25 per pass, -2.5 in all.** The new side of that sum held very closely. By steps of a1 with and without a use (5.19 against 3.99, and so on) G costs 1.20 each, V' 1.17 and 1.08, the tail .72: 5.37 for 5.35. Row tiles work side by side at the pace of one load, 1.05 - 8 x .112 = .15 inside a use and some .15 around it for the change of tile size, .28 forecast. The old side was overcounted: measured in the same way its seven uses cost 4 x .515 + 1.30 + 1.63 + .43 = 5.42 and not 5.56. So this part is worth -.05 per pass, -.5 in all, where the sum has -2.5.
- **What was not in it: the attend matmuls.** They gained .045 in each step of a1 and .01 to .02 in a0, about 3 us in all. The 2.27 us of passes 1 to 6 are this (48 x .045 = 2.16), and not the setup. The prediction's check "a pass of 38.1 instead of 38.39" came out at 37.99, and for that reason, not for the uses.
- **First steps, +2.0.** +.45 in a0 and +1.97 in a1: 2.4. Near in size in these two traces, though a0's share is +1.8 in the executions where its pass took 41.4; the mechanism was half of it. The wait for the wide lo part grew from 1.12 to 1.72 as forecast, but the move of the uses showed that a wait comes back elsewhere when it is taken away, since VectorE sets the pace, and that the granted clock behind it decides another 1.5.
- **VectorE's late steps, -.7.** Wrong in sign: +1.1. The prediction let the shorter work in one step pay for the other and took the waits as additive. They joined into one of 1.98, and the clock fell behind it, for another 1.5. Apart from that VectorE had as much to do as before.
- **Hidden things.** Right: GpSimd's pair took 1.43 (1.6 forecast) and replacing it changed nothing; no steady step waits for the tail copies or the subtraction. The ceiling was put at 1.9; with 2.41 the period grew by .28, so it lies at 2.1.

Of the rivals, (a) needs the tiles to take turns; the order of issue could have made that half true, for 12 us. (b), a clock that falls in the heads anyway, was right for a1 and wrong for a0. (c) needs what the experiment per head gave it. (d) is out: a pair of G costs .112 and each use its change of tile size. (e), that another wait catches the gain, is true in part: the first passes of both layers and pass 1 of a0 took back 3.5 us, not the whole. The Trainium skill's rule that a change of tiling mode drains TensorE ("TensorEngine Tiling (Array Packing)", key properties) agrees with the .22 to .31 that each use costs beyond its pairs of records; the Trainium skill's rule that a load goes by its columns ("TensorE: Matmul & The Clock Gate", LDWEIGHTS) agrees with the .112 between records of 64 rows in one tile, the same as for 128 rows [rows 4].

One size in it was loose: rival (a)'s 1158 for no tiles together is 13 less than its own terms give, 1123.9 + 2.5 + 45.

What stays open: the 1.5 to 3 us by which the medians moved more than the attention's stretches of the traces, what besides a wait's length decides whether the granted clock falls behind it, and what rule ties the pace of attend to the addresses.

## What to carry to other kernels

Two matmuls of 64 rows in different row tiles cost as one if they follow each other in turn in TensorE's order; with small outputs the pace is that of one load, so such a split breaks even with a block-diagonal product of the same work, and what it saves is the copies, zeroing and waits around it. Before costing a stall, look at what follows it, and in more than one trace: here 1.81 us of idle time cost 5.3 in one trace of the head of a0 and 3.6 in two others, and 1.98 in pass 1 cost 3.5 with the clock's fall, while 1.99 in another trace cost no clock and two of 1.2 cost none either. Spreading VectorE's bursts over steps was worth 3.5 in that pass. A difference of 1 to 2 us in a first pass, read from one trace each, can be the clock's and not the edit's. When a part gets faster that no edit touched, suspect where its operands came to lie, and move them by an empty strip before explaining it.

## What the runs showed of the hardware that was not expected

- Order of issue within row tiles: 16 records of 64 rows and 128 columns take 1.05 us in turns and 1.56 us as eight and eight, where 1.95 is the estimate for one after another (16 x .112 + .15).
- The place of operands in SBUF: 15 matmuls with 256 moved columns take between 1.830 and 1.881 us. One strip of 32 bytes made 1.874 of 1.830, another 1.881 of 1.860, and two made 1.857 of 1.875.
- The granted clock was 1.00 behind waits of 1.23 and 1.22 us and 0.50 behind one of 1.98 and one of 1.55, but also 1.00 behind one of 1.99 (odd heads behind even ones) and one of 1.59 (the better version), at the same places of the program. So the same code can take 1.5 us more or less per such wait; the first pass of a0 took 40.0 in four executions of the new order (the changed kernel twice, the best version, and that with a strip), and 41.4 in the kernel whose only edit is in a1.
